# A graph and mixture-of-experts kernel: groups of 8, 24, 32 and 24, 24, 16 tiles in place of eight groups of 16

**Profiler page.** One profiled execution on the slowest core, in us unless ns is written; L12 is line 12 of the kernel. 1 busy time (PEld: TensorE's weight loads), 2 busy tenths in 40 slices (PEclk: granted clock), 3 DMA queues, 4 the chain that ended last, 5 costly groups with the idle time before them and its releaser, 6 DMA issues. The chain is left out here.

```text
span 1381.3 us, 26482 instructions
## 1 busy us (share of the span) xinstructions
PE 1099.7 (80%) x8037; PEld 890.3 (64%) x8037; DVE 763.3 (55%) x2252; ACT 725.7 (53%) x1617; POOL 534.7 (39%) x591
## 2 busy tenths in 40 slices
PE   5789333998899999879897489888888889798940
PEld 3563222887767878757776467757766668698940
DVE  5656782563836555765455755646746446722231
ACT  2566441656456567546565446556556466454520
POOL 6000068637770710177100517200067300077765
PEclk9998556999999999999999599999899899999985
DMA  9220117534531322233112513201123202155732
GB/s 286 98 91 0 53 44 227 127 85 121 120 88 46 98 52 51 58 77 87 41 40 61 156 36 94 53 20 37 46 79 87 51 16 70 45 144 131 166 106 72
DMA packets 191518, 116.07 MB, mean 84 GB/s; under 512 B 113738, under 2 KB 173856, under 8 KB 191392
## 3 DMA queue, kind: packets, MB, share of 16 engines
q1 hardware_dynamic: 170912, 68.74, 19.6%
q0 software_dynamic: 20480, 45.71, 11.3%
HBM read 33.11 MB, written 57.15 MB: 65 GB/s over the span
## 5 line engine op out<-in xcount | busy, mean ns | idle before, releaser
L640 POOL DMA_INDIRECT arena<-slots_out,slot x256 | 246.9, 964 | 333.1 <-issue 204.3
L626 POOL DMA_INDIRECT slots_in<-arena,slot x128 | 127.4, 995 | 335.8 <-DVE slot L1532 274.0
L813 PE MATMUL ps<-hid,W1h 128*128 128x256 f16 x736 | 204.6, 278 | 37.2 <-issue 17.7
L1168 ACT ACTIVATE hid<-ps,bsum 128x256 f32<-128x256 f32 (+2 forms) x312 | 155.2, 566 | 125.9 <-PE ps L905 83.1
L1123 ACT ACTIVATE arena<-ps,eb 128x256 f32<-128x256 f32 x368 | 148.9, 475 | 122.3 <-PE ps L815 118.3
L1123 ACT ACTIVATE hid<-ps,eb 128x256 f32<-128x256 f32 x368 | 148.2, 474 | 115.9 <-PE ps L815 110.7
L814 PE MATMUL ps<-hid,W1h 128*128 128x256 f16 x736 | 204.6, 278 | 0.0
L815 PE MATMUL ps<-hid,W1l 128*128 128x256 f16 x736 | 204.4, 278 | 0.0
L829 PE MATMUL ps<-W,hid 128*128 x1472 | 185.5, 280 | 10.5 <-DVE hid L1550 9.4
L1550 DVE TENSOR_TENSOR hid<-ps,eb 128x256 f32<-128x256 f32 x184 | 77.9, 424 | 207.1 <-PE ps L829 191.4
L829 PE MATMUL ps<-W,arena 128*128 x1472 | 186.0, 281 | 7.1 <-DVE hid L1550 5.9
(11 more groups left out here) (248 smaller groups left out, 1914.7 us busy)
## 6 DMA issues: line engine op xcount, KB each, us to landing
slots_out<-hid SPq DMA_DIRECT2D x184, 128.0 KB
slots_in<-zero POOLq DMA_DIRECT2D x44, 256.0 KB, 6.8
arena<-in_L_ffn_W SPq DMA_DIRECT2D x16, 256.0 KB, 2.7
arena<-slots_out,slot POOLq DMA_INDIRECT x256
out<-x_tok SPq DMA_DIRECT2D x16, 256.0 KB
hid<-slots_in SPq DMA_TRANSPOSE x184
slots_in<-arena,slot POOLq DMA_INDIRECT x128
slots_in<-hid,slot POOLq DMA_INDIRECT x128
```

Of the source, the lines that this page charges most:

```text
L626: pool.indirect_dma_start(slots_in[inst % G], bass.IndirectOffsetOnAxis(ap=slot[:, inst, k, t:t + 1], axis=0), lnh[inst % 2][:, t, :], Non ...
L640: pool.indirect_dma_start(ygat[:, t, k, :], None, slots_out[inst], bass.IndirectOffsetOnAxis(ap=slot[:, inst, k, t:t + 1], axis=0))\
L813: mm(o, wh, b[:, 0:BLK], start=True, stop=False)
L1168: act.activation(gate[u % 2][:, gt, 0:w], ps[:, gt, 0:w], ACT.Tanh, scale=(1.0 if gt == 2 else 0.5) / (SC * HSC), bias=bsum[:, (p - 1) * 4 ...
```

**Starting point.**

- median of 3 runs: 1376.49 us (1375.6 to 1385.08)
- the profiled execution's own time: 1383.07 us
- its span in the trace: 1381.3 us
- TensorE (PE) busy: 1099.7 us, 80%
- VectorE (DVE) busy: 763.3 us, 55%
- ScalarE (ACT) busy: 725.7 us, 53%
- GpSimd (POOL) busy: 534.7 us, 39%
- mean granted TensorE clock: 0.911

**Task.**

```python
x = x + _L0_gnn_ref(_layernorm(x), adj, ...)     # two products with batch norms over all tokens
x = x + _L0_ffn_ref(_layernorm(x), ...)          # 8 experts, top 2
x = x + _L1_gnn_ref(_layernorm(x), adj, ...)     # two graph products, then LSTMs over 1, 2, 3, 4 steps
x = x + _L1_ffn_ref(_layernorm(x), ...)          # 8 experts, top 2

def _L0_ffn_ref(x, Wr, br, ln_g, ln_b, W1, b1, W2, b2):
    logits = xt @ Wr + br
    ...
    h = jax.nn.gelu(jnp.einsum('end,edh->enh', xe, W1) + b1[:, None, :], approximate=False)
    y = jnp.einsum('enh,ehd->end', h, W2) + b2[:, None, :]
    ...
    out = (weights[:, :, None] * sel).sum(axis=1)
```

**Patch.** Layer 0 takes its tiles in groups of 8, 24 and 32, layer 1 in groups of 24, 24 and 16. Scatters and gathers become steps of 4 tiles each ("z" and "y") with places of their own in the order, the gathered rows go through a ring of 4 chunks, the LSTM units share one set of buffers in place of two, the second layer's output bias is loaded when the first layer is done, and ORDER is new.

```diff
-G = 4
-GT = NT // G
 BLK = 256
-NBLK = (GT * P * TOP_K + E * (BLK - 1)) // BLK
-SLOTS = NBLK * BLK
-KMAX = GT * P // BLK
+GROUPS = ((0, 0, 8), (0, 8, 32), (0, 32, 64), (1, 0, 24), (1, 24, 48), (1, 48, 64))
+NI = len(GROUPS)
+NL0 = sum(1 for l, _, _ in GROUPS if l == 0)
+GMAX = max(end - first for _, first, end in GROUPS)
+BLOCKS = [((end - first) * P * TOP_K + E * (BLK - 1)) // BLK for _, first, end in GROUPS]
+FIRST = [sum(BLOCKS[:i]) for i in range(NI + 1)]
+NB0, NB = FIRST[NL0], FIRST[NI]
+NBMAX = max(BLOCKS)
+BUFFER = (0, 1, 2, 1, 2, 0)
+BUFFERS = max(BUFFER) + 1
+BUFFER_BLOCKS = [max(b for b, k in zip(BLOCKS, BUFFER) if k == i) for i in range(BUFFERS)]
+KMAX = GMAX * P // BLK
+PARTS = 4
+PTILES = NT // PARTS
 NCH = NT // 4
+RINGC = 4
...
-ORDER = ("......................................xxxx..xxxxxx..xxxxx.xx.x.xx.xxx..x.x.x...xxxx...xx..xx..xxxxxx"
-         ".xx.xxxx.xx.xx..xxxx.xxxx..xxxxkxx.x.xkxxsxxx..xk.xxkxx...x..xx...xxx.xx..x.x.xx..xxsxx....xxx..x.x."
-         "x.x.x.x.xxxx.x..k.x.k.x..x.xx.xx..xk.xxxx.xxx.x.x..x..xxx..xxk..xx..x..xxx..x.xx......x.sxxxx..x..xx"
-         "...k...s..xx.x.x....xxx..xx..x.x.xx..xx..x..x.x.xx.x.....x..x.x.xxkx...x.xxx.x.k..xxx..x..x..x..v..v"
-         "v.vv.v.v.v.xx.xs...x.x..xx.x.x......kx..xx..xx..x.x.xxx..xx..x..xx..x.x.x..xxs.x.xx.x.k....x..x..x.."
-         "x..xx..x.x.x..xxk..xx..k..x.xx.xx.xx.xx.sxx.........xx.x.....x..x.x.x.xx.xx..xk.x.xxx..yxx..x..s.xx."
-         "..x.x...xx......xx..x..xx....xx.x.x.x...xx.kx.xxk..x..xx.x.x.x.x.x.x........xx.x.xxxxxxxxxxxxxxxxxxx"
-         "xkxkyxxxxxxxxxxxxxx.xxxxxkxxkxxxxxxxkxxxxxxkxxxxxxxxxxyxkxxxxxkxxkxxkykkkk")
+ORDER = ("............................z.....z....x..xx.xx.z.xzz.z.zxxxx......xx.xx.x.x.xxx..x..x..x.x...xx..x."
+         "x.x....xxz..y.xx.xxxxxxxx.yxxxxxkxxzkxxxzxs.xx.zxz..zzx..xxxxxxxxxxxxxzx.x.xxx.x.xx..xxx.zx.xxxxxxxx"
+         "x.xx.x.y...xyyxxx..yxxk..xx..xkx.xs.xx.....k.x..xx..xx..x..x..xk..x..xxx..xs.x.xx..x..xx.x.....x..xx"
+         "y..xx..xk.x.xxx..xx..x..xxxy..k..xx..x..xxx.xx.x..x..xs...x.xx...x....x.x...xx.xxxz......x..xzx..xx."
+         ".x.zxz.yy....vvy..k.z.vv..kz.v.s..vv..v.k...y..xx..xxx..k..xx....xy..xxx..x..x.y.xxs.yx.xx.x.k...k.x"
+         "..xx..xx.y.kx.x.xxkx..xx..x..xxx..x..x..x..xx..x.x.xs..x............x...x.xzzzzxz.x.s....x..xx..xzx."
+         "...xx..x..x..xxx..x....x.x.xx.x.y...y.x..xx.y.xykx..y..xxx..x..xkx..xxx..x..kx..x..xxx.xx.xx.....x.."
+         ".x..x...xx.xyxxxxxxxxxxxkzxxzxkxxxxxxxzzxxxxxxyxxxxyykxxxyxxxxxxxykxxxxxxxxxxxxxxxxxxxxxkxkxxkyxxxxx"
+         "xxx.ykkkyyykkk")
 
 
 def main_steps():
-    def prep(l, g):
-        steps = [("PG", g, c) for c in range(4)] if l == 0 else []
-        steps += [("PS", l, g), ("PL", l, g), ("PT", l, g, 0), ("PT", l, g, 1), ("PX", l, g, 0), ("PT", l, g, 2),
-                  ("PX", l, g, 1), ("PT", l, g, 3), ("PX", l, g, 2), ("PX", l, g, 3)]
-        return steps + [("PR", l, g), ("PC", l, g), ("Z", G * l + g), ("PW", l, g)]
+    def prep(i):
+        l, first, end = GROUPS[i]
+        chunks = [l * NCH + c for c in range(first // 4, end // 4)]
+        steps = [("PG", i, c) for c in chunks] if l == 0 else []
+        steps.append(("PS", i))
+        for k in range(len(chunks) + 2):
+            if k < len(chunks):
+                steps.append(("PL", i, chunks[k]))
+            if 0 < k <= len(chunks):
+                steps.append(("PT", i, chunks[k - 1]))
+            if k > 1:
+                steps.append(("PX", i, chunks[k - 2]))
+        return steps + [("PR", i), ("PC", i), ("PW", i)]
...
-    steps = [("A",)] + prep(0, 0) + [("W",)]
-    for g in range(1, G):
-        steps += prep(0, g)
-    for g in range(G):
-        steps += unit(2 * g) + unit(2 * g + 1) + prep(1, g)
+    steps = [("A",)] + prep(0) + [("W",)]
+    for i in range(1, NL0):
+        steps += prep(i)
+    for u in range(UNITS):
+        steps += unit(u)
+        for i in range(NL0, NI):
+            if GROUPS[i][2] == (u + 1) * UT:
+                steps += prep(i)
...
-    beside = {"k": iter([("K", i, c) for i in range(2 * G) for c in range(GT // 4)]),
+    beside = {".": iter(main_steps()),
+              "z": iter([("Z", i, l * NCH + c) for i, (l, a, b) in enumerate(GROUPS) for c in range(a // 4, b // 4)]),
+              "y": iter([("Y", q) for q in range(2 * NCH)]),
+              "k": iter([("K", q) for q in range(2 * NCH)]),
               "s": iter([("S", u) for u in range(UNITS)]),
-              "v": iter([("V", e) for e in range(E)]),
-              "y": iter([("Y", i) for i in range(G, 2 * G)])}
+              "v": iter([("V", e) for e in range(E)])}
...
-        lnx = carve(1, GT * D).rearrange("p (t d) -> p t d", t=GT)
-        lnh = [carve(1, GT * D).bitcast(F16).rearrange("p (t d) -> p t d", t=GT) if i else
-               area(GT * D).bitcast(F16).rearrange("p (t d) -> p t d", t=GT) for i in range(2)]
+        lnx = carve(1, 16 * D).rearrange("p (t d) -> p t d", t=16)
+        taken[0] = NT // 2 * P
+        lnh = [area(4 * D) for _ in range(3)] + [carve(1, 4 * D) for _ in range(5)]
+        lnh += [o2T[:, 4 * D * k:4 * D * (k + 1)] for k in range(8)]
+        lnh = [v.bitcast(F16).rearrange("p (t d) -> p t d", t=4) for v in lnh]
...
-        for _ in range(2):
-            hT.append(carve(0, QT * P).bitcast(F16).rearrange("p (s n) -> p s n", s=2))
...
+        hT = carve(0, QT * P).bitcast(F16).rearrange("p (s n) -> p s n", s=2)
...
+                    sp.wait_ge(result_ready, NB0)
+                    sp.dma_start(eb2[:, :, :], fb2[1].partition_broadcast(P)).then_inc(down_bias_loaded, 16)
...
-            def scatter(inst):
-                if inst < G:
-                    pool.wait_ge(slots_filled[inst], 16 * ZFILLS)
-                else:
-
-                    pool.wait_ge(up_done, 2 * (inst - G + 1) * NBLK)
-                pool.wait_ge(slots_ready, inst + 1)
-                for t in range(GT):
+            def scatter(inst, q):
+                l, first, end = GROUPS[inst]
+                b, t0 = BUFFER[inst], 4 * (q - l * NCH)
+                if t0 == first:
+                    if b in BUFFER[0:inst]:
+
+                        last = max(i for i in range(inst) if BUFFER[i] == b)
+                        pool.wait_ge(up_done, 2 * FIRST[last + 1])
+                    else:
+                        pool.wait_ge(slots_filled[b], 16 * -(-BUFFER_BLOCKS[b] // 2))
+                    pool.wait_ge(slots_ready, inst + 1)
+                for t in range(t0, t0 + 4):
                     for k in range(TOP_K):
                         pool.indirect_dma_start(
-                            slots_in[inst % G], bass.IndirectOffsetOnAxis(ap=slot[:, inst, k, t:t + 1], axis=0),
-                            lnh[inst % 2][:, t, :], None).then_inc(scattered[inst % G], 16)
-                if inst == 0:
-                    fill_slots(2)
-                    fill_slots(3)
-
-            def gather(inst):
-                for q in range(2):
-                    pool.wait_ge(result_stored[q], 16 * (((inst + 1) * NBLK + 1 - q) // 2))
-                for t in range(GT):
-                    if inst > 0 and t % 4 == 0:
-                        pool.wait_ge(combined, (inst - 1) * (GT // 4) + t // 4 + 1)
+                            slots_in[b], bass.IndirectOffsetOnAxis(ap=slot[:, l, k, t:t + 1], axis=0),
+                            lnh[t // 4][:, t % 4, :], None).then_inc(scattered[inst], 16)
+                if inst < BUFFERS - 2 and t0 + 4 == end:
+                    fill_slots(inst + 2)
+
+            def gather(q):
+                l, c = divmod(q, NCH)
+                inst = max(i for i, (m, first, _) in enumerate(GROUPS) if m == l and first <= 4 * c)
+                for r in range(2):
+                    pool.wait_ge(result_stored[r], 16 * ((FIRST[inst + 1] + 1 - r) // 2))
+                if q >= RINGC:
+                    pool.wait_ge(combined, q - RINGC + 1)
+                for t in range(4 * c, 4 * c + 4):
                     for k in range(TOP_K):
                         pool.indirect_dma_start(
-                            ygat[:, t, k, :], None, slots_out[inst],
-                            bass.IndirectOffsetOnAxis(ap=slot[:, inst, k, t:t + 1], axis=0))\
-                            .then_inc(gathered[t // 4], 16)
+                            ygat[:, t % (4 * RINGC), k, :], None, slots_out[inst],
+                            bass.IndirectOffsetOnAxis(ap=slot[:, l, k, t:t + 1], axis=0))\
+                            .then_inc(gathered[q % RINGC], 16)
...
             def normalise_unit(u):
...
+                if u > 0:
+                    act.wait_ge(state_split, u * NS)
...
```

More of the change, by code:

```diff
@@ L138, in step_order @@
                 plan.append(("Ub", n))
-                if n % NBLK:
+                if n not in FIRST:
                     plan.append(("D", n - 1))
             half += 1
-            step = None
-        else:
-            step = next(main) if mark == "." else next(beside[mark])
```

(186 more changed lines are left out.)

406 lines of the change are left out of this document (205 added, 201 removed).

**Outcome.** New time over old: 0.946, so faster.

The changed kernel takes 1306.47 us (median of 4 runs, 1304.75 to 1308.54); in the same comparison the kernel before took 1380.78 us. The ratio is 0.946, with an interval of 0.9409 to 0.9512.

The account below looks back on a forecast made before the run. TensorE was taken to set the pace from 290 to 1200 us, busy 788 of 910 us. From 1376 us, minus 43 for blocks, minus 12 at the start, plus 15 in the middle, gave 1336 us, range 1300 to 1365 us.

Parts of the forecast that it names:

- Fourteen blocks fewer: Expert blocks in both layers: 170 in place of 184, each worth 3.10 us on full TensorE, so 43 us less.
- The start: Stretch from 165 to 245 us: 16 first scatter issues in place of 32, second group's routing behind first blocks; 12 us less.
- Between the layers: Around the expert weight swap: 23 main steps without a block against 9, 7 more LSTM pairs exposed; 15 us more.
- The LSTM buffer and the end: Single LSTM buffer costs little, units already run in order; the 63 us from 1320 us on stay.
- The feared way to a loss: First group's 15 blocks (47 us) do not cover 48 scatters, GpSimd holds later ones; about 1405 us; slower by over 1%: 0.07.

**Why the prediction was right in sign and its largest term, and too small in size.**

The forecast was 1336 us, in a range of 1300 to 1365 us; the kernel takes 1306.47 us against 1380.78 us for the one before. The time fell by 74 us where 40 were forecast, and the new time lies only 6 us above the lower end of the range: three terms were off, all to the same side. The main cause is the one named first: unequal groups need 170 expert blocks in place of 184, and with 14 blocks put back the kernel took 42.1 us more.

**Fourteen blocks fewer: 43 us forecast, 42.1 us measured.** This step held. With 14 empty blocks put back and everything else as changed the kernel took 1348.58 us, 42.1 us more. TensorE's busy time fell by 43.2 us with the whole change; that this agrees with the forecast to 0.2 us is luck, as the 14 blocks alone added 47.4 us to it when put back. A block costs about what stands between two starts in the dense part, 3.10 us: where the blocks lie TensorE was busy for 885 of 987 us after the change.

**The start: 12 us forecast, 23.5 us measured; the term was mis-sized, and half its reason was wrong.** The prediction gave two reasons, fewer scatters ahead of the first block and the second group's routing moved behind it. With the routing put back ahead of the first block that block came 9.4 us later, but the kernel took 1306.76 us: the move is worth nothing, because layer 0 is then 9.3 us shorter, 5.7 us of it at the first block of the second group (a wait of 4.3 us against 10.0). With a first group of 16 tiles at the same number of blocks the first block started at 225.1 us, as before the change, against 202 us, and the kernel took 1343.12 us, which includes about 7 us more idle time in layer 0 whose cause was not separated. The scatters were priced at about 1 us each from their mean busy time; the issues in the timeline are 1.26 us apart (0.96 busy and 0.30 between), and 16 fewer of them are 20 us. The prediction also left out that a group of 8 tiles is prepared sooner: the first scatter started at 169.5 us in place of 176.4. Together the last scatter starts 27.9 us earlier (188.5 us against 216.4). The first block gained 23 us of that, as in the changed kernel TensorE no longer waited for the slots there but had steps of the second group ahead of it, and started the block 0.2 us after its last product for them. The Trainium skill, "Perfetto Trace Analysis", section "Per-instruction lifecycle: what the profiler-reported window actually captures", says that such a slice on GpSimd ends when the descriptors are written and leaves out the movement of the data. The trace agrees: at the end of the changed kernel the last gather's slice is followed by 2.48 us of DMA before VectorE goes on.

**Between the layers: 15 us of loss forecast, 0.8 us measured. This step failed.** It counted 23 main steps with no block beside them in place of 9, and charged each further pair of LSTM steps its visible ScalarE (ACT) and VectorE operations, 2.8 us. TensorE was idle for 24.0 us there before and 24.8 us after, while its work in it grew from 10.9 to 38.7 us. The waits for those operations are there: all 24.8 us stand in the LSTM units, or 2.2 us for each of the 11.5 pairs. What the forecast left out is what had stood there before the change: one wait of 13.2 us for the norm of a layer 1 group and one of 3.7 us for the swapped weights, both gone from this stretch, beside 7.2 us at an LSTM unit. Nor would fewer steps have made the stretch much shorter, because GpSimd's queue of 24 gathers and 16 scatters runs without a pause from 705 to 757 us in it. Taking 12 of the steps out left it 61.0 us long against 63.5, with TensorE waiting 17.3 us for slots at its end, and the kernel took 1345.0 us, 38.5 us more. The Trainium skill, "Perfetto Trace Analysis", section "Optimizing DMA Performance", names this pattern: a DMA-bound stretch in which the issuing engine's own track is solid with DMA slices. The trace agrees where the steps were taken out, with slices of mostly 0.94 to 0.98 us and 0.30 us between them for 52.6 us; in the changed kernel GpSimd's track looks the same, but the steps ended about 4 us later than the queue needed.

**Layer 1: nothing forecast, 12.6 us of idle time gone.** The prediction had no such term. What the runs show: the new code with the old groups and old order has the old idle time there (60.6 us against 60.4 before and 47.8 after; the whole kernel 1376.95 us), so buffers and chunks did not do it; and moving LSTM steps from between the layers into layer 1 brings it to 65.9 us. By TensorE's waits, 8.4 us of the 12.6 are gone from the products of the LSTM units (36.6 us before, 28.2 after) and 2.8 us from the waits for slots. That fits a simple reading, that steps which fill the stretch between the layers no longer cost waits in layer 1. It is not fully shown, because the moved steps stood at crude places.

**The LSTM buffer and the end: no change forecast, none found.** The new code alone is at a ratio of 0.9972 (0.995 to 0.9995), and the idle time behind the last block is 50.5 us against 51.3. The feared way to a loss, a first group whose 15 blocks do not cover the second group's scatters, is there, but as a single wait of 10.0 us. It had been put at 20 us at each of three group changes and 30 us at the swap, about 1405 us; added to the other terms these give 1411 us or more.

**What to carry to other kernels.**

Where groups are padded to whole blocks, count the blocks of every grouping first: here each of the 14 blocks saved was worth its full 3 us, and a small first group brings the first block forward by the preparation and the issues that it does not have to wait for. Price an idle stretch by the waits that stand in it now and by what ends it: here 27.8 us of work moved into one left its idle time as it was, and work taken out of it shortened it by 2.5 us only, because another engine's queue was nearly as long. An earlier first block is worth only as much as the feed of the second group can follow; look at the next wait of the same kind before counting the gain.

**What the runs showed of the hardware.**

An indirect DMA of 128 rows mostly takes GpSimd 1.24 to 1.26 us from issue to issue, 0.94 to 0.96 us of slice and 0.30 us between, in gathers and scatters alike; some slices last up to 1.4 us, and the mean slice of the changed kernel was 972 ns for a gather and 982 ns for a scatter. The count of issues times that gives the earliest time for a group's first block: with 12 steps fewer between the layers, layer 1's first block started 5.35 us after the last scatter's slice had ended.

TensorE's mean granted clock between the layers was 0.87 of 2.4 GHz in the changed kernel, where it was busy for 38.66 of 63.5 us, and 0.63 with 12 steps taken out (19.84 of 61.0 us), so less of that stretch ran at the higher of its two levels. With 14 blocks put back it was 0.79, at 41.39 of 65.6 us, so the busy time does not settle it alone.
